# A streamed-weight kernel: the last two pieces of every slab fetched by one DMA instead of two

## The chip, the cores and the metric

The kernel runs on one core of one Trainium2 chip. The metric is the device time of one launch in microseconds (us). It is measured as a median over runs, and a further execution was recorded by the hardware profiler.

## The reference, cut to what matters

A small convolution gives a first guess `y` of 10,368 numbers (32 channels of 18 x 18, padded) for each of 32 images. Five gradient steps then fit it against a fixed matrix `W_exp` of 8,192 x 10,368 float32 numbers (340 MB). Each step reads the whole matrix, and uses it twice.

```python
def step(fy, _):
    r = flat_x - fy @ W_exp.T          # (32, 8192), first product
    e = jnp.sqrt(jnp.sum(r * r))
    grad = -(r / e) @ W_exp            # (32, 10368), second product
    return (fy - LR * grad, e)
flat_y, energies = jax.lax.scan(step, flat_y, None, length=5)
opt = flat_y.reshape(B, C_OUT, HP, HP)[:, :, P:-P, P:-P]
return opt + _conv(x, Wbyp, 0)         # and x is added at the end
```

## The kernel before

The 8,192 rows of the matrix are cut into **slabs** of 192 rows, 42 of them, and a **head** of 128 rows in front. One of the five passes over the matrix is a head and 42 slabs, 43 steps. The 10,368 columns are cut into four quarters of 2,592, and each quarter lies on 32 of the 128 partitions, so one slab gives every partition six rows (`XS`) of 2,592 columns.

A slab comes from memory in six **pieces** by columns: pieces 0 to 3 have 512 columns (12,288 B in one run for each partition, six rows of 512 floats), piece 4 has 288 (6,912 B) and piece 5 has 256 (6,144 B). Each piece is one DMA of 128 runs, issued by SyncE (SP) in `load_piece` (L209 to L211) or, for the head with four rows, `load_head` (L213 to L216). Each piece of each of the two slab buffers has a semaphore `landed[b][n]`.

For a slab four things happen in order:

- VectorE (DVE) transposes the slab in ten **chunks** (`turn`, L417 to L428), called t0 to t9 below. `PIECE_OF` says from which piece a chunk takes its columns: two chunks from each of pieces 0 to 3, t8 (nine blocks of 32 columns) from piece 4, t9 (eight blocks) from piece 5. The first chunk of a piece waits for the piece to land (L420 and L421).
- TensorE (PE) multiplies each turned chunk by the transposed guess `fT` (`product1`, L577 to L590). After t9 the sum is complete, ScalarE copies it out (L360), PE folds it over the four quarters (`fold_y`, L598), and VectorE transposes the residual into `sT` (L464).
- PE uses `sT` with the untransposed slab for the second product, `product2` for pieces 0 to 3 (L610), then `product2_last` for pieces 4 and 5 (L622). They run one step late: between chunk 0 and chunk 1 of the next slab's `product1`.
- The end of `product2` raises `main_done`, and the end of `product2_last` raises `last_done`. SP waits for `main_done` before it issues pieces 0 to 3 of the slab after the next into the freed buffer, and for `last_done` before pieces 4 and 5 (`load_slab`, L242 to L249).

The order of VectorE in a step is t0, `sT` of the slab before, t1 to t9. The order of PE is fold, chunk 0, `product2`, `product2_last`, chunks 1 to 9. At the end of a pass (`pass_end`) the gradient is moved into place and `fT` is updated while the head and the first slab of the next pass are loaded. ScalarE also loads 24 KB of `x` for each step on its own queue (`load_x`).

Of the kernel before, what the change touches and what calls it, by code (L numbers as in the profile page):

```python
# [18 lines left out]
P = 128  # L19
QUADS = 4  # L20
Q = P // QUADS
BANK = 512
# [4 lines left out]
XS = 6  # L27
ROWS = XS * Q
SLABS = DX // ROWS
HEAD_ROWS = DX - SLABS * ROWS  # L30
HEAD_XS = HEAD_ROWS // Q
QUARTER = DY // QUADS
BLOCKS = QUARTER // Q
BUFS = 2
# [5 lines left out]
HALVES = [288, 256]  # L40
WIDTHS = [BANK] * 4 + HALVES
STARTS = [sum(WIDTHS[:n]) for n in range(6)]
PIECES = len(WIDTHS)
assert sum(WIDTHS) == QUARTER

CHUNKS = 10
PIECE_OF = [0, 0, 1, 1, 2, 2, 3, 3, 4, 5]
CHUNK_AT = [0, 8, 16, 24, 32, 40, 48, 56, 64, 73, BLOCKS]
# [10 lines left out]
F0_PARTS = [slice(0, 2 * BANK), slice(2 * BANK, QUARTER)]  # L59


def build(nc, x_in, w_conv_in, w_pieces, w_left, w_right, head_pieces, head_left, head_right, out):
    xn_dram = nc.dram_tensor("xn_scratch", (B, DX), F32, kind="Internal").ap()
    f_dram = nc.dram_tensor("f_scratch", (B, DY), F32, kind="Internal").ap()
    res_dram = nc.dram_tensor("res_scratch", (B, C * HW), F32, kind="Internal").ap()
# [1 line left out]
    with ExitStack() as ctx:  # L67
        def sb(name, shape):
            return ctx.enter_context(nc.sbuf_tensor(name, shape, F32))

        def sem(name):
            return ctx.enter_context(nc.semaphore(name))

        slabs = sb("slab", [P, BUFS * XS * QUARTER])
# [5 lines left out]
        rest = [slabs[:, i * REST:(i + 1) * REST] for i in range(BUFS)]  # L80
# [35 lines left out]
        room, at = wT[:, CHUNK_AT[8] * ROWS:], 0  # L116
# [48 lines left out]
        x_zeroed = sem("x_zeroed")  # L165
        g_zeroed = sem("g_zeroed")

        landed = [[sem(f"landed{b}_{n}") for n in range(PIECES)] for b in range(BUFS)]
        x_landed = [sem(f"x_landed{b}") for b in range(BUFS)]
        t_ready = sem("t_ready")  # L170
        t_used = sem("t_used")
# [18 lines left out]

        block = ctx.enter_context(nc.Block())

        def piece_of(p, b, n, xs=XS):

            if xs == HEAD_XS:

                at = XS * (STARTS[4] - BANK) if n == 4 else xs * (STARTS[4] if n == 5 else STARTS[n])
                assert n == 4 or at + xs * WIDTHS[n] <= XS * (STARTS[4] - BANK)
                return rest[b][:, at:at + xs * WIDTHS[n]]
            if n == 0:  # L200
                return first_piece[(b - p) % 2]
            return rest[b][:, XS * (STARTS[n] - BANK):XS * (STARTS[n] + WIDTHS[n] - BANK)]

        def chunk_of_wT(n, xs):
            return wT[:, CHUNK_AT[n] * ROWS:CHUNK_AT[n] * ROWS + (CHUNK_AT[n + 1] - CHUNK_AT[n]) * xs * Q]

        @block.sync
        def _(sp):
            def load_piece(m, p, b, n):  # L209
                source = w_pieces[m - 1, n] if n < 4 else (w_left, w_right)[n - 4][m - 1]  # L210
                nc.sync.dma_start(piece_of(p, b, n), source).then_inc(landed[b][n], 16)  # L211

            def load_head(p, b):  # L213
                for n in range(PIECES):
                    source = head_pieces[0, n] if n < 4 else (head_left, head_right)[n - 4][0]
                    nc.sync.dma_start(piece_of(p, b, n, HEAD_XS), source).then_inc(landed[b][n], 16)  # L216

            for k in range(QUADS):
                sp.dma_start(x_raw[k * C:(k + 1) * C].rearrange("p (i s) -> p i s", s=HW), x_images[k]
                             ).then_inc(x_loaded, 16)  # L220
            load_head(0, 0)
            for n in range(3):
                load_piece(1, 0, 1, n)
            for h in range(2):
                sp.wait_ge(conv_relu, QUADS + 2 * h)
                if h == 1:
                    sp.wait_ge(relu_dve, 2)
                for r in range(QUADS):
                    sp.dma_start(f_images[r, h], f0_pad[r * C:(r + 1) * C, h::2]).then_inc(f0_stored, 16)
            sp.wait_ge(f0_stored, 16 * 2 * QUADS)  # L230
            for part, cols in enumerate(F0_PARTS):
                for q in range(2):
                    sp.dma_start(f0_rows[q * Q:(q + 1) * Q, cols], f_quarters[q][:, cols]).then_inc(f0_loaded[part], 16)
            sp.wait_ge(res_done, QUADS)
            for k in range(QUADS):
                sp.dma_start(res_images[k], x_raw[k * C:(k + 1) * C].rearrange("p (i s) -> p i s", s=HW)
                             ).then_inc(res_stored, 16)

            sp.wait_ge(f_ready, 6)
            sp.wait_ge(xn_stored, 16 * QUADS)  # L240

            def load_slab(m, S, p, b):  # L242

                sp.wait_ge(main_done, S - 1)
                for n in range(4):
                    load_piece(m, p, b, n)
                sp.wait_ge(last_done, S - 1)
                for n in range(4, PIECES):
                    load_piece(m, p, b, n)  # L249

            for p in range(PASSES):
                first, b = p * STEPS, p % 2
                if p > 0:

                    sp.wait_ge(main_done, first - 1)
                    sp.wait_ge(last_done, first - 1)
                    load_head(p, b)
                    load_piece(1, p, 1 - b, 0)

                    sp.wait_ge(main_done, first)  # L260
                for n in range(1 if p > 0 else 3, 4):
                    load_piece(1, p, 1 - b, n)
                if p > 0:
                    sp.wait_ge(last_done, first)
                for n in range(4, PIECES):
                    load_piece(1, p, 1 - b, n)
                if p == 0:
                    sp.wait_ge(res_stored, 16 * QUADS)
                load_piece(2, p, b, 0)

                sp.wait_ge(main_done, first + 1)
                for n in range(1, 3):
                    load_piece(2, p, b, n)
                sp.wait_ge(last_done, first + 1)
                for n in range(3, PIECES):
                    load_piece(2, p, b, n)
                load_slab(3, first + 3, p, 1 - b)
                with sp.Fori(0, SLABS // 2 - 2) as i:
                    for j in range(2):
                        load_slab(i * 2 + (4 + j), i * 2 + (first + 4 + j), p, (b + j) % 2)  # L280
                load_slab(SLABS, first + SLABS, p, b)

            sp.wait_ge(main_done, PASSES * STEPS - 1)
            sp.wait_ge(last_done, PASSES * STEPS - 1)
            for q in range(QUADS):
                sp.dma_start(res_end[q * Q:(q + 1) * Q], res_quarters[q]).then_inc(res_back, 16)
            sp.wait_ge(summed, 1)
            for q in range(QUADS):
                sp.dma_start(out_quarters[q], result[q * Q:(q + 1) * Q]).then_inc(out_stored, 16)
            sp.wait_ge(out_stored, 16 * QUADS)  # L290
# [88 lines left out]
        def _(dve):  # L379
# [37 lines left out]
            def turn(p, S, n, b, loads, xs=XS, free=False):  # L417

                piece = PIECE_OF[n]
                if STARTS[piece] == CHUNK_AT[n] * Q:  # L420
                    dve.wait_ge(landed[b][piece], loads * 16)  # L421
                if not free:

                    dve.wait_ge(t_used, S * CHUNKS + (n + 1 - CHUNKS))  # L424
                at, blocks = CHUNK_AT[n] - STARTS[piece] // Q, CHUNK_AT[n + 1] - CHUNK_AT[n]
                to = chunk_of_wT(n, xs).rearrange("p (i x d) -> p x i d", x=xs, d=Q)
                of = piece_of(p, b, piece, xs).rearrange("p (x i a) -> p x i a", x=xs, a=Q)[:, :, at:at + blocks]
                nc.vector.transpose(to, of).then_inc(t_ready, 1)  # L428

            for n in range(EARLY):  # L430
                turn(0, 0, n, 0, 1, HEAD_XS, free=True)
# [10 lines left out]
            for n in range(EARLY, EARLY + 2):  # L442
                turn(0, 0, n, 0, 1, HEAD_XS, free=True)
# [9 lines left out]
            for n in range(EARLY + 2, CHUNKS):  # L453
                turn(0, 0, n, 0, 1, HEAD_XS, free=True)
# [280 lines left out]
```

## Time and profile before

| | |
|---|---|
| median of 3 runs | 4151.89 us (4151.77 to 4152.57) |
| profiled execution, its time | 4150.45 us |
| profiled execution, its span | 4148.7 us, 1.75 us less than its time |
| PE busy | 3955.5 us (95%) |
| VectorE busy | 3809.8 us (92%) |
| data moved | 1713.55 MB, mean 413 GB/s |
| SP's DMA queue, share of 16 engines' span that packets took | 98.7% |
| pieces 0 to 3 | 840 issues of 1,536 KB |
| piece 4 (`w_left`) | 210 issues of 864 KB, 19.5 us from issue to landing |
| piece 5 (`w_right`) | 210 issues of 768 KB, 20.9 us from issue to landing |

The shares are means over the launch. Three of them stand above 90%, so which one sets the time is only to be read from the order of events within a slab. The time from issue to landing contains the wait behind what was issued earlier on the same queue. The granted TensorE clock was 0.997 over the span.

### The profile page before, as it was taken

What the parts mean: (1) busy time and instruction counts of PE and PEld (TensorE: products, weight loads), DVE (VectorE), ACT (ScalarE), POOL (GpSimd) and SP (SyncE); (2) the same over time, 40 slices, a digit from 0 to 9 for tenths busy, and PEclk for the clock granted to TensorE, in tenths of its full rate; (3) what the DMA queues carried; (4) which work ended last, traced back from release to release, by engine and by line L of the source; (5) the groups of instructions that cost most, each with busy time, mean ns of one, the idle gap of its engine ahead of it and who ended that gap; (6) DMA issues with size and microseconds to landing.
All of it is one profiled execution on the core that took longest, in us unless ns stands there. A gap on an engine that the chain in (4) does not pass through costs nothing.

```text
span 4148.7 us, 190196 instructions
## 1 busy us (share of the span) xinstructions
PE 3955.5 (95%) x88180; PEld 2540.2 (61%) x88180; DVE 3809.8 (92%) x2486; ACT 210.6 (5%) x661; POOL 7.3 (0%) x13
## 2 busy tenths in 40 slices
PE   6999999999999999999999999999999999999998
PEld 4666666656666666566666665666666566666665
DVE  6999999999999999999999999999999899999997
ACT  0000000000000000000000000000000000000000
POOL 0000000000000000000000000000000000000000
PEclk9999999999999999999999999999999999999999
DMA  8999999999999999999999999999999999999997
GB/s 325 418 423 423 422 423 422 423 388 420 423 422 423 422 423 422 385 423 423 423 423 423 422 414 392 423 423 423 422 423 422 408 397 423 423 422 423 422 423 295
DMA packets 201550, 1713.55 MB, mean 413 GB/s; under 512 B 24720, under 2 KB 35824, under 8 KB 91120
## 3 DMA queue, kind: packets, MB, share of 16 engines
q1 hardware_dynamic: 189664, 1704.96, 98.7%
q10 hardware_dynamic: 11792, 7.13, 0.6%
q8 instruction: 84, 1.38, 0.1%
q14 instruction: 10, 0.08, 0.0%
HBM read 1707.52 MB, written 4.47 MB: 413 GB/s over the span
## 4 chain that ended last, share of the span: by engine, by line
PE 45%; DMA 42%; DVE 10%; issue 2%; SPq 0%; DVEq 0%; ACT 0%; ACTq 0%
DMA slab<-w_pieces 41%; PE bank L610 33%; DVE wT L428 9%; PE bank L587 9%; PE bank L622 2%; PE bank L598 1%; PE bank L558 0%; DVE fT L499 0%; SPq L211 0%; DVEq L424 0%; ACT y_sb L360 0%; DMA slab<-f_scratch 0%; DMA slab<-x 0%; PE bank L662 0%; DVE wT L506 0%
## 5 line engine op out<-in xcount | busy, mean ns | idle before, releaser
L428 DVE STREAM_TRANSPOSE wT<-slab 128x1536 f32<-128x1536 f32 (+2 forms) x2150 | 3669.9, 1755 | 248.8 <-DMA slab<-w_pieces 245.2
L587 PE MATMUL bank<-wT,fT 128*32 128x192 f32 (+1 forms) x34830 | 1617.7, 327 | 110.3 <-DVE wT L428 95.1
L587 PEld LDWEIGHTS bank<-wT,fT 128*32 128x32 f32 x34830 | 1124.5, 110 | 601.0 <-DVE wT L428 226.7
L610 PE MATMUL bank<-slab,sT 32*32 32x512 f32 x40960 | 1416.5, 597 | 13.6 <-issue 10.2
L610 PEld LDWEIGHTS bank<-slab,sT 32*32 32x32 f32 x40960 | 757.0, 103 | 543.8 <-issue 274.4
L622 PE MATMUL bank<-slab,sT 64*64 64x256 f32 (+1 forms) x10240 | 668.9, 394 | 1.8 <-issue 1.8
L622 PEld LDWEIGHTS bank<-slab,sT 64*64 64x64 f32 x10240 | 460.2, 133 | 277.0 <-issue 178.7
L360 ACT ACTIVATE y_sb<-bank 128x192 f32<-128x192 f32 (+1 forms) x215 | 70.9, 330 | 3463.5 <-PE bank L587 3463.5
L598 PE MATMUL bank<-y_sb,fold_to 128*128 128x192 f32 (+1 forms) x860 | 196.3, 351 | 26.5 <-ACT y_sb L360 1.1
L598 PEld LDWEIGHTS bank<-y_sb,fold_to 128*128 128x128 f32 x860 | 133.3, 189 | 106.8 <-ACT y_sb L360 106.8
L464 DVE STREAM_TRANSPOSE sT<-bank 128x384 f32<-128x384 f32 (+1 forms) x215 | 117.2, 545 | 37.5 <-PE bank L598 37.2
L363 ACT ACTIVATE squares<-sT 128x384 f32<-128x384 f32 (+1 forms) x215 | 111.9, 521 | 383.6 <-DVE sT L464 383.6
L574 PE MATMUL bank<-x_rows,minus_fold 128*32 128x192 f32 (+1 forms) x430 | 104.6, 325 | 2.5 <-DVE bank L451 2.5
L574 PEld LDWEIGHTS bank<-x_rows,minus_fold 128*32 128x32 f32 x430 | 47.2, 110 | 25.3 <-issue 3.4
L363 ACT ACTIVATION_READ_ACCUMULATOR squares<-sT (+1 forms) x215 | 40.1, 187 | 0.0
L558 PE MATMUL bank<-wT,squares 32*32 32x256 f32 x576 | 17.8, 533 | 10.9 <-issue 7.3
L499 DVE SCALAR_TENSOR_TENSOR fT<-bank,e_col,fT 128x512 f32<-128x512 f32 (+2 forms) x30 | 18.2, 649 | 7.9 <-PE bank L662 7.9
L558 PEld LDWEIGHTS bank<-wT,squares 32*32 32x32 f32 x576 | 11.6, 124 | 16.2 <-issue 14.1
L488 DVE STREAM_TRANSPOSE wT<-bank 128x512 f32<-128x512 f32 x20 | 12.5, 680 | 7.1 <-PE bank L610 7.1
L438 DVE TENSOR_SCALAR wT<-bank 128x256 f32<-128x256 f32 x2 | 0.8, 422 | 17.3 <-PE bank L558 17.3
L543 PE MATMUL bank<-gn_mv,slab 128*128 128x16 f32 x2 | 0.6, 368 | 11.8 <-DVE gn_mv L396 11.8
L393 DVE BATCH_NORM_STATS2 gn<-slab 128x6 f32<-128x256 f32 x8 | 2.7, 411 | 5.7 <-DMA slab<-x 5.7
(49 smaller groups left out, 60.9 us busy)
## 6 DMA issues: line engine op xcount, KB each, us to landing
slab<-w_pieces SPq DMA_DIRECT2D x840, 1536.0 KB, 12.7
slab<-w_left SPq DMA_DIRECT2D x210, 864.0 KB, 19.5
slab<-w_right SPq DMA_DIRECT2D x210, 768.0 KB, 20.9
slab<-head_pieces SPq DMA_DIRECT2D x20, 1024.0 KB, 10.2
x_rows<-xn_scratch ACTq DMA_DIRECT2D x210, 24.0 KB, 5.4
slab<-head_left SPq DMA_DIRECT2D x5, 576.0 KB, 13.3
slab<-head_right SPq DMA_DIRECT2D x5, 512.0 KB, 14.0
f_scratch<-wT SPq DMA_DIRECT2D x8, 162.0 KB, 5.0
```

What stands on the lines that cost most here:

```text
L360: nc.scalar.activation(y_sb[:, 0:xs * Q], y_bank[b][:, 0:xs * Q], ACT.Copy).then_inc(y_copied, 1)
L363: nc.scalar.activation(squares[:, 0:xs * 2 * B], sT[:, 0:xs * 2 * B], ACT.Square, accum_out=energy[:, bass.ds(m, 1)]).then_inc(squared, 1)
L428: nc.vector.transpose(to, of).then_inc(t_ready, 1)
L464: nc.vector.transpose(sT[:, 0:cols], y_bank[b][:, 0:cols]).then_inc(s_ready, 1)
L488: nc.vector.transpose(gT[:, q * BANK:(q + 1) * BANK], g_bank[q][:, :]).then_inc(g_turned, 1)
L499: nc.vector.scalar_tensor_tensor(here, g_bank[n][:, 0:cols], e_col[:, 3:4], here, ALU.mult, ALU.add).then_inc(f_ready, 1)
L558: last = nc.tensor.matmul(banks[4 * h + k][r * C:(r + 1) * C, 0:HW], w_conv[rows, t, :], padded[rows, 2 * r + h, kh:kh + H, kw:kw + H], st ...
L574: nc.tensor.matmul(y_bank[b][0:B, 0:xs * Q], minus_fold[:, :], x_rows[:, b, 0:xs * Q], start=True, stop=False)
L587: done = nc.tensor.matmul(y[k * B:(k + 1) * B], fT[:, block * B:(block + 1) * B], turned[:, i * rows:(i + 1) * rows], start=(0 < block < Q ...
L598: last = nc.tensor.matmul(to[:, half], fold_to[:, half].rearrange("p q b -> p (q b)"), y_sb[:, 0:xs * Q], start=True, stop=True)
L610: last = nc.tensor.matmul(g_bank[q][n * B:(n + 1) * B, :], sT[rows, at:at + B], piece_of(p, b, n, xs)[rows, x * BANK:(x + 1) * BANK], star ...
L622: last = nc.tensor.matmul(g_bank[4 + pair][2 * h * B:2 * (h + 1) * B, 0:HALVES[h]], sT[rows, 2 * x * B:2 * (x + 1) * B], piece_of(p, b, 4 ...
```

## The change

Pieces 4 and 5 of a slab lie one behind the other for each partition, in memory as in the buffer, and one DMA fetches both: 128 runs of 13,056 B (the head's 8,704 B). A slab has five issues instead of six and five semaphores for each buffer. The columns keep their order, 288 first, 256 behind, and `piece_of` still gives each of the two to its consumers. The matrix is laid out in this form on the host (`w_rest`, `head_rest`). Chunk t8 waits for the common landing. Chunk t9 waits for no landing any more. The head's piece 4, which before had a place of its own in the buffer, lies in front of its piece 5.

```diff
+LOADS = 5
-        landed = [[sem(f"landed{b}_{n}") for n in range(PIECES)] for b in range(BUFS)]
+        landed = [[sem(f"landed{b}_{n}") for n in range(LOADS)] for b in range(BUFS)]
+        def load_of(p, b, n, xs=XS):
+            if n < 4:
+                return piece_of(p, b, n, xs)
+            if xs == HEAD_XS:
+                return rest[b][:, xs * STARTS[4]:xs * QUARTER]
+            return rest[b][:, XS * (STARTS[4] - BANK):]
...
             def load_piece(m, p, b, n):
-                source = w_pieces[m - 1, n] if n < 4 else (w_left, w_right)[n - 4][m - 1]
-                nc.sync.dma_start(piece_of(p, b, n), source).then_inc(landed[b][n], 16)
+                source = w_pieces[m - 1, n] if n < 4 else w_rest[m - 1]
+                nc.sync.dma_start(load_of(p, b, n), source).then_inc(landed[b][n], 16)
...
                 sp.wait_ge(last_done, S - 1)
-                for n in range(4, PIECES):
+                for n in range(4, LOADS):
                     load_piece(m, p, b, n)
...
                 piece = PIECE_OF[n]
-                if STARTS[piece] == CHUNK_AT[n] * Q:
+                if STARTS[piece] == CHUNK_AT[n] * Q and n < CHUNKS - 1:
                     dve.wait_ge(landed[b][piece], loads * 16)
```

On SP, the last slab of a pass and the head of the next (names: `w_left` and `w_right` are pieces 4 and 5, sizes are partitions x floats), before:

```order
L211 DMA slab<-w_pieces 128x3072 [waits main_done]
L211 DMA slab<-w_pieces 128x3072 x3
L211 DMA slab<-w_left 128x1728 [waits last_done]
L211 DMA slab<-w_right 128x1536
L216 DMA slab<-head_pieces 128x2048 [waits last_done,main_done]
L216 DMA slab<-head_pieces 128x2048 x3
L216 DMA slab<-head_left 128x1152
L216 DMA slab<-head_right 128x1024
```

and with the change:

```order
L217 DMA slab<-w_pieces 128x3072 [waits main_done]
L217 DMA slab<-w_pieces 128x3072 x3
L217 DMA slab<-w_rest 128x3264 [waits last_done]
L222 DMA slab<-head_pieces 128x2048 [waits last_done,main_done]
L222 DMA slab<-head_pieces 128x2048 x3
L222 DMA slab<-head_rest 128x2176
```

The waits on SP stand where they stood; one issue behind each `last_done` is gone.

On VectorE, the chunks t6 to t9 of a slab of buffer 0 and the `sT` behind them, before:

```order
L428 STREAM_TRANSPOSE wT<-slab 128x6x8x32 [waits t_used,landed0_3]
L428 STREAM_TRANSPOSE wT<-slab 128x6x8x32 [waits t_used]
L428 STREAM_TRANSPOSE wT<-slab 128x6x9x32 [waits t_used,landed0_4]
L428 STREAM_TRANSPOSE wT<-slab 128x6x8x32 [waits t_used,landed0_5]
L464 STREAM_TRANSPOSE sT<-bank 128x384 [waits y_folded]
```

and with the change:

```order
L434 STREAM_TRANSPOSE wT<-slab 128x6x8x32 [waits t_used,landed0_3]
L434 STREAM_TRANSPOSE wT<-slab 128x6x8x32 [waits t_used]
L434 STREAM_TRANSPOSE wT<-slab 128x6x9x32 [waits t_used,landed0_4]
L434 STREAM_TRANSPOSE wT<-slab 128x6x8x32 [waits t_used]
L470 STREAM_TRANSPOSE sT<-bank 128x384 [waits y_folded]
```

The transposes keep their order and size. `landed0_4` now counts the landing of both pieces, so the landing of piece 5 is waited for one transpose earlier, at t8.

## Rows read from the trace of the kernel before

**Rows 1.** The page: span, busy times, and the queue of SP's transfers.

```profile
span 4148.7 us, 190196 instructions
...
PE 3955.5 (95%) x88180; PEld 2540.2 (61%) x88180; DVE 3809.8 (92%) x2486; ACT 210.6 (5%) x661; POOL 7.3 (0%) x13
...
q1 hardware_dynamic: 189664, 1704.96, 98.7%
```

**Rows 2.** Timeline of VectorE in mid-pass: start, duration, count, idle before and its releaser.

```profile
1006.29 1.78 DVE L428 STREAM_TRANSPOSE wT<-slab 128x1536 f32<-128x1536 f32 x1 [0.74 <-DMA slab<-w_pieces]
...
1013.81 3.44 DVE L428 STREAM_TRANSPOSE wT<-slab 128x1536 f32<-128x1536 f32 x2 [0.30 <-DMA slab<-w_pieces]
1017.49 6.96 DVE L428 STREAM_TRANSPOSE wT<-slab 128x1536 f32<-128x1536 f32 x4 [0.25 <-DMA slab<-w_pieces]
1025.21 1.78 DVE L428 STREAM_TRANSPOSE wT<-slab 128x1536 f32<-128x1536 f32 x1 [0.76 <-DMA slab<-w_pieces]
1026.92 0.54 DVE L464 STREAM_TRANSPOSE sT<-bank 128x384 f32<-128x384 f32 x1
...
1032.75 3.44 DVE L428 STREAM_TRANSPOSE wT<-slab 128x1536 f32<-128x1536 f32 x2 [0.31 <-DMA slab<-w_pieces]
1036.44 6.96 DVE L428 STREAM_TRANSPOSE wT<-slab 128x1536 f32<-128x1536 f32 x4 [0.26 <-DMA slab<-w_pieces]
```

**Rows 3.** The same timeline in narrow windows: t7 with t8, then t9.

```profile
1019.20 3.59 DVE L428 STREAM_TRANSPOSE wT<-slab 128x1536 f32<-128x1536 f32 x2
...
1022.72 1.74 DVE L428 STREAM_TRANSPOSE wT<-slab 128x1536 f32<-128x1536 f32 x1
```

**Rows 4.** Timeline of SP's issues there: start, duration, count.

```profile
1000.49 0.33 SPq L211 DMA_DIRECT2D slab<-w_right  x1
1015.78 1.88 SPq L211 DMA_DIRECT2D slab<-w_pieces  x4
```

**Rows 5.** DMA issues: count, KB, us to landing; that of 1000.49, then all.

```profile
slab<-w_right SPq DMA_DIRECT2D x1, 768.0 KB, 20.9
...
slab<-w_pieces SPq DMA_DIRECT2D x840, 1536.0 KB, 12.7
...
x_rows<-xn_scratch ACTq DMA_DIRECT2D x210, 24.0 KB, 5.4
```

**Rows 6.** The chain that ended last, there: start, us, what ran.

```profile
1015.78 9.29 DMA slab<-w_pieces
...
1025.10 0.07 DVEq L424
1025.17 0.05 issue
...
1034.71 9.29 DMA slab<-w_pieces
```

**Rows 7.** Timeline of PE in the same stretch.

```profile
1018.59 5.71 PE L587 MATMUL bank<-wT,fT 128*32 128x192 f32 x130
1024.51 0.86 PE L587 MATMUL bank<-wT,fT 128*32 128x192 f32 x16 [0.20 <-DVE wT L428]
...
1025.81 0.92 PE L598 MATMUL bank<-y_sb,fold_to 128*128 128x192 f32 x4
1027.05 0.98 PE L587 MATMUL bank<-wT,fT 128*32 128x192 f32 x16 [0.32 <-DVE wT L428]
```

**Rows 8.** The chain shortly after the start of the second pass.

```profile
932.65 0.92 PE bank L598 x4
...
951.03 0.92 PE bank L598 x4
```

**Rows 9.** Waits over the whole run: us in total, times, longest.

```profile
DVE wT L428 <- DMA slab<-w_pieces: 245.2, 560, 2.6
```

**Rows 10.** Timelines of VectorE and PE in the last step of the first pass.

```profile
844.69 6.96 DVE L428 STREAM_TRANSPOSE wT<-slab 128x1536 f32<-128x1536 f32 x4 [0.26 <-DMA slab<-w_pieces]
...
846.77 6.36 PE L587 MATMUL bank<-wT,fT 128*32 128x192 f32 x146
```

More of the change, by code:

```diff
@@ L59, with build @@
 F0_PARTS = [slice(0, 2 * BANK), slice(2 * BANK, QUARTER)]
-def build(nc, x_in, w_conv_in, w_pieces, w_left, w_right, head_pieces, head_left, head_right, out):
+def build(nc, x_in, w_conv_in, w_pieces, w_rest, head_pieces, head_rest, out):
     xn_dram = nc.dram_tensor("xn_scratch", (B, DX), F32, kind="Internal").ap()
@@ L191, in build @@
         block = ctx.enter_context(nc.Block())
+        def load_of(p, b, n, xs=XS):
[4 more added lines that the diff above has]
+            return rest[b][:, XS * (STARTS[4] - BANK):]
         def piece_of(p, b, n, xs=XS):
             if xs == HEAD_XS:
-                at = XS * (STARTS[4] - BANK) if n == 4 else xs * (STARTS[4] if n == 5 else STARTS[n])
-                assert n == 4 or at + xs * WIDTHS[n] <= XS * (STARTS[4] - BANK)
-                return rest[b][:, at:at + xs * WIDTHS[n]]
+                return rest[b][:, xs * STARTS[n]:xs * (STARTS[n] + WIDTHS[n])]
             if n == 0:
@@ L209, in load_piece @@
             def load_piece(m, p, b, n):
-                source = w_pieces[m - 1, n] if n < 4 else (w_left, w_right)[n - 4][m - 1]
-                nc.sync.dma_start(piece_of(p, b, n), source).then_inc(landed[b][n], 16)
+                source = w_pieces[m - 1, n] if n < 4 else w_rest[m - 1]
+                nc.sync.dma_start(load_of(p, b, n), source).then_inc(landed[b][n], 16)
             def load_head(p, b):
-                for n in range(PIECES):
-                    source = head_pieces[0, n] if n < 4 else (head_left, head_right)[n - 4][0]
-                    nc.sync.dma_start(piece_of(p, b, n, HEAD_XS), source).then_inc(landed[b][n], 16)
+                for n in range(LOADS):
+                    source = head_pieces[0, n] if n < 4 else head_rest[0]
+                    nc.sync.dma_start(load_of(p, b, n, HEAD_XS), source).then_inc(landed[b][n], 16)
             for k in range(QUADS):
@@ L264, in _ @@
                     sp.wait_ge(last_done, first)
-                for n in range(4, PIECES):
+                for n in range(4, LOADS):
                     load_piece(1, p, 1 - b, n)
@@ L274, in _ @@
                 sp.wait_ge(last_done, first + 1)
-                for n in range(3, PIECES):
+                for n in range(3, LOADS):
                     load_piece(2, p, b, n)
@@ L709, in by_quarter @@
         return (np.ascontiguousarray(main.reshape(slabs, 4, P, xs * BANK)),
-                np.ascontiguousarray(rows[..., STARTS[4]:STARTS[5]].reshape(slabs, P, xs * HALVES[0])),
-                np.ascontiguousarray(rows[..., STARTS[5]:].reshape(slabs, P, xs * HALVES[1])))
+                np.concatenate([rows[..., STARTS[4]:STARTS[5]].reshape(slabs, P, xs * HALVES[0]),
+                                rows[..., STARTS[5]:].reshape(slabs, P, xs * HALVES[1])], axis=2))
     w = np.asarray(L0_conv_W_exp)
-    w_pieces, w_left, w_right = by_quarter(w[HEAD_ROWS:], XS)
-    head_pieces, head_left, head_right = by_quarter(w[:HEAD_ROWS], HEAD_XS)
+    w_pieces, w_rest = by_quarter(w[HEAD_ROWS:], XS)
+    head_pieces, head_rest = by_quarter(w[:HEAD_ROWS], HEAD_XS)
     arrays = {
@@ L723 @@
         "w_pieces": w_pieces,
-        "w_left": w_left,
-        "w_right": w_right,
+        "w_rest": w_rest,
         "head_pieces": head_pieces,
-        "head_left": head_left,
-        "head_right": head_right,
+        "head_rest": head_rest,
     }
```

## The prediction, made before the changed kernel ran

> **What bounds the kernel now.** I read the page first. PE is busy 95% of the span, VectorE 92%, and the packets of SP's queue fill 98.7% of the time of the 16 DMA engines [rows 1]. Three numbers that high do not say which one sets the time, so I went to one slab in mid-pass.
>
> There the chain of waits is a loop: SP issues at 1015.78, piece 0 lands 9.29 us later, VectorE turns it, PE runs the second product, and its end lets SP issue again at 1034.71 [rows 6]. The period is 34.71 - 15.78 = 18.93 us. It looks like a latency loop through all engines, and the next question is whether the 9.29 us are transfer or queue. Piece 5 of the slab before was issued at 1000.49 and landed 20.9 us later, at 1021.39 [rows 4, 5]. So when SP issues at 1015.78, the queue still holds work for 1021.39 - 15.78 = 5.6 us, and piece 0 follows directly behind it: 1015.78 + 9.29 = 1025.07, which is 3.68 us after piece 5. The next rows give 3.69 us as the transfer time of such a piece. The queue never runs dry; an issue that came up to 5.6 us later would change nothing. The loop closes only on paper, and **the rate of the DMA queue is the bound** here.
>
> The engines agree. VectorE waits for a landing three times in a slab, at t0, t4 and t6 [rows 2], and PE waits for VectorE before chunk 9 [rows 7]. The run has 560 waits of this kind [rows 9], so some 560 / 3 = 187 of the 215 steps (head or slab) are of this sort. The other 28, five or six around each start of a pass, go by PE: from fold to fold 951.03 - 932.65 = 18.38 us [rows 8], with VectorE or PE as the limit and DMA engines idle at times.
>
> **The change part by part.** *One issue less for a slab.* The bytes are the same, so the gain is what an issue costs beyond its bytes. To find it I compare stretches of the queue. From t4's start to t6's (both wait for a landing in the same manner) one piece of 1,536 KB is moved: 17.49 - 13.81 = 3.68 and 36.44 - 32.75 = 3.69 us [rows 2, 5]. Between the landing that releases t6 and the landing of the next piece 0, three issues are moved: pieces 4, 5 and 0. Piece 0 landed at 1025.07 and 1044.00 (issue plus 9.29) [rows 6], t6 started at 1017.49 and 1036.44 [rows 2], so 7.57 us on average from t6's start, plus the time w from the landing to t6's start. For t0 this time is 1025.21 - 1025.07 = 0.14 us, of which 0.07 is a queue operation ahead of it [rows 2, 6]. For t6 it is not shown: at least the 0.05 of plain issue, at most the 0.14. I take 0.11, nearer to the t0 row. Then the three issues take 7.57 + 0.11 = 7.68, and pieces 4 and 5 together 7.68 - 3.69 = 3.99 us. Their 1,632 KB, moved at the rate of a 1,536 KB piece, would take 3.69 x 1632 / 1536 = 3.92 us. The second issue costs 0.07 us; with w at its ends 0.01 to 0.10.
>
> A second estimate: the slab has 18.93 us; four pieces (14.76) and the merged rest (3.92) leave 0.25 for the 24 KB of `x` [rows 5] and the one extra issue. By bytes the `x` rows take 3.69 x 24 / 1536 = 0.06; if their own issue costs as much as any other, an issue costs (0.25 - 0.06) / 2 = 0.09. The `x` rows are short and may cost more, so I stay with 0.07 and keep 0.03 to 0.09 for the range. Sum: 187 x 0.07 = **13.1 us** less (5.6 to 16.8). The steps that go by PE gain nothing: there the transfers have time to spare.
>
> The Trainium skill (DMA: Bandwidth & Descriptors, Anatomy of one DMA) gives every DMA a fixed cost of about 2.0 us, most of it the receipt of the last write; saved once for each of 187 slabs, that would be some 370 us. The trace disagrees with that use of it: three issues pass in 7.68 us, and three times 2.0 would leave 1.7 us for 3,168 KB. The receipt lies beside the next transfer, and only a small rest of an issue stands in the queue.
>
> *The wait moves from t9 to t8.* Today t7 starts at 1019.20, and t9 at 1022.72. Two transposes in a row start 3.44 - 1.74 = 1.70 us apart, so t8 starts at 1020.9 [rows 2, 3]. With the change it waits for piece 5's bytes, landed at 1021.39, and starts 0.14 later, at 1021.53: **0.65 us later**. What is queued behind it on VectorE are t9, then t0 of the next slab. t9 ends at 1022.72 + 1.74 + 0.65 = 1025.11, and t0 starts at 1025.21 today, held by piece 0's landing [rows 2, 3]. So t0 is just not touched, with 0.1 us to spare.
>
> Who waits for t9: PE's chunk 9, which starts at 1024.51 today and then at 1025.16; then the copy and the fold, which ends at 1025.81 + 0.92 + 0.65 = 1027.38 instead of 1026.73 [rows 7]. `sT` started at 1026.92, held by t0 on VectorE; it will start at about 1027.45, and end at 1028.0 [rows 2]. PE's chunk 0 has its last block behind `sT`: it ended at 1027.05 + 0.98 = 1028.03 [rows 7], and now its last 0.12 us come after 1028.0, so `product2` starts 0.2 us later. That makes `main_done` and SP's issue 0.2 us later, which the 5.6 us of queue hide. VectorE had waited 0.30 us for t4 and 0.25 for t6 [rows 2], which take up the half microsecond that `sT` came late. PE had waited 0.20 us before chunk 9 and will wait longer there. In mid-pass the delay costs **nothing**; without the cover of the queue it would cost up to 0.65 us a slab.
>
> At the end of a pass nothing is queued behind. In the last step t9 ends at 844.69 + 6.96 = 851.65, and PE gets to chunk 9 at 846.77 + 6.36 x 130 / 146 = 852.43 [rows 10]: 0.78 us of cover for 0.65 of delay. But the 0.2 us by which `product2` starts later in that step are on PE's way to the end. I put 0.25 for each of five passes: **1.2 us** more (0 to 0.9 each, the upper end if chunk 9 waits too).
>
> Sum: -13.1 + 1.2 = -11.9 us. The profiled execution took 4150.45 us (span 4148.7 [rows 1]), 1.4 below the median of the runs; the difference is applied to the median: 4151.89 - 11.9 = **4140.0 us**.
>
> **The rivals.** *A (little saved, "same").* Of the cost of an issue only the low end goes away, 0.03 us: the 13,056 B run costs the engine nearly what the two runs did. Then 187 x 0.03 = 5.6 less, 1.2 more: 4147.5. For it: w is not shown, and at its low end even less remains. Against it: the second estimate gives more, not less. The Trainium skill (DMA: Bandwidth & Descriptors, Why small descriptors are slow) speaks for it: about three cycles of overhead for a packet, and joining runs is worth it only up to 256 B; three cycles on a 6,144 B run of 192 beats are 1.5%, by estimate 0.03 us of piece 5's transfer. The rows of mid-pass put the likelier value at twice that.
>
> *B (the run is cut again).* The change doesn't do what it says for the engines: a run longer than the 12,288 B that the trace shows is split into two packets. Then nothing is saved and the 1.2 us remain: 4153. Against it: nothing in the rows shows a cut, and the step beyond 12,288 B is only 6%.
>
> *C (slower).* The delay of t8 falls into PE's loop. PE needs 18.38 us a step when nothing holds it [rows 8]; if chunk 9 has to wait 0.65 us in each step and the following work is pushed as a whole, the step becomes 19.03 instead of 18.93, and 187 x 0.10 = 19 us are lost: 4171. It decides from the point where VectorE ends t9 so late that the waits before t4 and t6 (0.55 us together) no longer absorb it: an additional 0.1 us at t8, for instance a longer time from landing to start. Against it: t8 depends on the landing alone, which comes at the rate of the queue, and PE's start of chunk 9 then also follows the queue.
>
> **How the numbers follow.** The forecast, with an issue's cost of 0.05 to 0.09 us, gives 4136 to 4144: chance 0.70. A: 0.15 (4144 to 4149). B: 0.08 (4150 to 4154). C: 0.07 (4160 to 4171). A measurement of this kernel can tell about 0.2%, 8.3 us, from no change, so the line for faster is 4143.6; the forecast lies below it but for a small part, which A makes up at its edge. Faster 0.71, same 0.22, slower 0.07. The range starts at 0.09 a slab and no loss at the ends (4135) and takes in A, up to 4149; B and C are left out, with the 0.15 that they hold.
>
> **What would show it.** In the changed kernel: 18.86 us from t0 to t0 in mid-pass; 3.92 us for the merged transfer (t6's start to t0's start about 0.07 shorter, 7.65 instead of 7.72); a wait of about 0.65 us before t8, where there was none; t0 still waiting for its piece, but only 0.1 us or less; `sT` idle before it for half a microsecond; waits before t4 and t6 shorter than 0.3; and still over five microseconds of queue at each issue. Steps of 18.38 us after the start of a pass stay as they are. The prediction is wrong if the period of mid-pass does not fall (A, B), or if it rises with PE waiting before chunk 9 and without a wait for piece 0 (C).

## The result, and the profile after

| | before | changed |
|---|---|---|
| median, runs of the first comparison | 4152.35 us (18 runs) | 4142.62 us (18 runs) |
| ratio, 95% interval | | 0.9979 (0.9973 to 0.9985) |
| profiled execution, its time | 4150.45 us | 4140.39 us |

By the ratio the change takes away 8.7 us (6.2 to 11.2), 0.21%. The forecast was 11.9 us less, 4140.0, with 4135 to 4149 as its range.

The page of the changed kernel: span, busy time, SP's queue, and the shares of the chain that ended last (compare [rows 1]).

```profile
span 4138.6 us, 189387 instructions
...
PE 3995.1 (97%) x88180; PEld 2541.7 (61%) x88180; DVE 3832.9 (93%) x2486; ACT 210.5 (5%) x661; POOL 7.3 (0%) x13
...
q1 hardware_dynamic: 158704, 1704.95, 98.4%
...
PE 73%; DVE 12%; DMA 7%; issue 5%; ACT 2%; SPq 0%; DVEq 0%; ACTq 0%
...
slab<-w_rest SPq DMA_DIRECT2D x210, 1632.0 KB, 20.7
```

The bytes are the same, with 30,960 packets fewer: 27,520 of data (128 for each of 210 slabs and 5 heads) and 3,440 of under 512 B (16 for each of the 215 issues that are gone). The last chain line is the one to be careful with: before, transfers were 42% of the chain, now they are 7%. Read alone, it says that the kernel has become bound by PE. The rows of mid-pass say otherwise. VectorE there (compare [rows 2]; start, duration, count, idle before and its releaser):

```profile
999.40 5.50 DVE L434 STREAM_TRANSPOSE wT<-slab 128x1728 f32<-128x1728 f32 x3 [0.48 <-PE bank L593]
1005.36 0.58 DVE L470 STREAM_TRANSPOSE sT<-bank 128x384 f32<-128x384 f32 x1 [0.45 <-PE bank L604]
1005.86 11.91 DVE L434 STREAM_TRANSPOSE wT<-slab 128x1536 f32<-128x1536 f32 x7
1018.26 5.49 DVE L434 STREAM_TRANSPOSE wT<-slab 128x1728 f32<-128x1728 f32 x3 [0.49 <-PE bank L593]
1024.21 0.58 DVE L470 STREAM_TRANSPOSE sT<-bank 128x384 f32<-128x384 f32 x1 [0.46 <-PE bank L604]
1024.72 11.90 DVE L434 STREAM_TRANSPOSE wT<-slab 128x1536 f32<-128x1536 f32 x7
1037.09 5.50 DVE L434 STREAM_TRANSPOSE wT<-slab 128x1728 f32<-128x1728 f32 x3 [0.48 <-PE bank L593]
```

and SP's issues there (compare [rows 4]):

```profile
1016.28 0.33 SPq L217 DMA_DIRECT2D slab<-w_rest  x1
1032.05 1.88 SPq L217 DMA_DIRECT2D slab<-w_pieces  x4
```

The group of three is t8, t9 and t0 of the next slab, without a gap that the row shows; the group of seven is t1 to t7. The one wait for data that these rows show is now ahead of t8, 0.48 us, and the profile puts it down to PE. But the common issue left at 1016.28, and 20.7 us later is 1036.98; t8 starts 0.11 us after that. It waits for the landing. The other semaphore of t8, `t_used`, counts every chunk that PE finishes, so PE's newest chunk always looks like the one that released it, although the chunk that t8 needs was done a step earlier. t0 still starts 0.14 us after its own piece has landed, as before. The step takes (1037.09 - 999.40) / 2 = 18.84 us, before it took 18.92. From t0 to t0, as a mean over slabs 8 to 37 of all five passes (150 steps), it is 18.83 us for 18.91; below this is called the mean step.

PE in the same stretch (compare [rows 7]):

```profile
1021.95 0.86 PE L593 MATMUL bank<-wT,fT 128*32 128x192 f32 x16 [0.24 <-DVE wT L434]
...
1023.26 0.92 PE L604 MATMUL bank<-y_sb,fold_to 128*128 128x192 f32 x4
1024.11 1.26 PE L593 MATMUL bank<-wT,fT 128*32 128x192 f32 x16
1025.29 6.58 PE L616 MATMUL bank<-slab,sT 32*32 32x512 f32 x192
```

Chunk 0 of the next slab (1024.11) now begins as soon as the fold leaves PE, and `product2` follows at 1025.29. Before, it started here:

```profile
1027.95 6.57 PE L610 MATMUL bank<-slab,sT 32*32 32x512 f32 x192
```

In both kernels that is 0.50 us after the end of `sT` (1026.92 + 0.54 = 1027.46 before [rows 2], 1024.21 + 0.58 = 1024.79 now): the last block of chunk 0 waits for `sT` (`with_s` in `product1`), and `product2` stands behind it. Counted from the landing of the slab's last piece, `product2` starts after 1027.95 - 1021.39 = 6.56 us before and 1025.29 - (1018.26 - 0.11) = 7.14 us now; over the 150 steps the difference is 0.57 us.

SP's issue at 1032.05 finds a queue that holds work until 1036.98: 4.9 us, where it was 5.6. That is still enough: piece 0 lands 3.69 us after the last piece of the slab before it, within 0.03 us in each of the 150 steps, in both kernels. The landings also show the saved issue itself: from the landing of piece 3 to that of the slab's last piece it takes 3.99 us before and 3.92 now, as means.

### The profile page after: what moved, and what is told of

Its sections match the earlier page's. It is cut to its first block, busy times and chain, and to the rows that moved or that the text cites. A ratio compares the mean times of both kernels' runs of the same rounds, so it can differ in the third digit from the quotient of the medians.

```text
span 4138.6 us, 189387 instructions
## 1 busy us (share of the span) xinstructions
PE 3995.1 (97%) x88180; PEld 2541.7 (61%) x88180; DVE 3832.9 (93%) x2486; ACT 210.5 (5%) x661; POOL 7.3 (0%) x13
## 2 busy tenths in 40 slices
DMA packets 170590, 1713.54 MB, mean 414 GB/s; under 512 B 21280, under 2 KB 32384, under 8 KB 32640
## 4 chain that ended last, share of the span: by engine, by line
PE 73%; DVE 12%; DMA 7%; issue 5%; ACT 2%; SPq 0%; DVEq 0%; ACTq 0%
PE bank L616 31%; PE bank L593 23%; PE bank L628 14%; DVE wT L434 12%; DMA slab<-w_rest 7%; PE bank L604 4%; ACT y_sb L366 2%; PE bank L564 0%; DVE fT L505 0%; DMA slab<-f_scratch 0%; PE bank L668 0%; DMA slab<-x 0%; DVEq L525 0%; SPq L217 0%; DVE wT L512 0%
## 5 line engine op out<-in xcount | busy, mean ns | idle before, releaser
L593 PE MATMUL bank<-wT,fT 128*32 128x192 f32 (+1 forms) x34830 | 1671.3, 327 | 60.3 <-DVE wT L434 46.6
L616 PE MATMUL bank<-slab,sT 32*32 32x512 f32 x40960 | 1415.3, 597 | 11.9 <-issue 8.5
## 6 DMA issues: line engine op xcount, KB each, us to landing
slab<-w_rest SPq DMA_DIRECT2D x210, 1632.0 KB, 20.7
```

Source lines behind the costliest of these rows:

```text
L593: done = nc.tensor.matmul(y[k * B:(k + 1) * B], fT[:, block * B:(block + 1) * B], turned[:, i * rows:(i + 1) * rows], start=(0 < block < Q ...
L616: last = nc.tensor.matmul(g_bank[q][n * B:(n + 1) * B, :], sT[rows, at:at + B], piece_of(p, b, n, xs)[rows, x * BANK:(x + 1) * BANK], star ...
```

## The experiments

Each ratio is against the kernel before on the same chip; differences in us are the ratio's, with the ends of its 95% interval. The theory at their start: an issue costs 0.07 us in the queue, and the later wait of t8 costs something where passes begin or end. Rivals: the gain belongs to the 128 longer runs, not to the issue; the later wait costs in every slab; PE has become the bound.

### The change once more, and its wait alone

```diff
 # e2: six issues as before
+                if n == CHUNKS - 2:
+                    dve.wait_ge(landed[b][PIECES - 1], loads * 16)   # t8 waits for piece 5; t9 for none
```

> The changed kernel once more, beside the next three on one chip. If the gain is the cost of one issue (0.07 us in the queue for each slab in mid-pass, 187 slabs), less a cost at the starts and ends of passes of 1 to 4 us: 9 to 12 us less than before. If the first comparison owed part of its gain to chance: between 0 and 6 us less.

> Six issues as before, but t8 waits for the landing of piece 5 and t9 for none: the later wait alone, without the saved issue. My prediction's step (covered in mid-pass, 0.25 us at each end of a pass): 1 us more than before, 18.9 us from t0 to t0 as before. If the later wait costs more at the starts of the passes, where the changed kernel's trace lost some 4 us: 3 to 5 us more. If it pushes PE's loop (rival C): 19 us more, 19.0 us a slab.

The change again: 4142.15 us, ratio 0.9976 (0.9967 to 0.9985), 10.0 us less (6.2 to 13.7). The wait alone: 4156.68 us, ratio 1.0012 (1.0003 to 1.0021), 5.0 us more (1.2 to 8.7). In mid-pass of the wait alone VectorE shows

```profile
1002.09 3.64 DVE L430 STREAM_TRANSPOSE wT<-slab 128x1728 f32<-128x1728 f32 x2 [0.62 <-PE bank L589]
...
1008.05 0.58 DVE L466 STREAM_TRANSPOSE sT<-bank 128x384 f32<-128x384 f32 x1 [0.39 <-PE bank L600]
...
1021.02 5.42 DVE L430 STREAM_TRANSPOSE wT<-slab 128x1728 f32<-128x1728 f32 x3 [0.65 <-PE bank L589]
1026.97 0.58 DVE L466 STREAM_TRANSPOSE sT<-bank 128x384 f32<-128x384 f32 x1 [0.54 <-PE bank L600]
```

with 18.93 us from t8 to t8, and 18.92 from `sT` to `sT`, the period of before. The mean step is 18.91 us, that of before. The wait costs nothing there, yet the launch is longer. So the loss lies at the ends or starts of passes. Together, by these ratios, the saved issues bring about 10.0 + 5.0 = 15 us, and the wait takes a third of that back. Both intervals are wide; the traces below show 13.5 us saved and 2.5 given back in the changed kernel.

### Runs or issues

```diff
 # e3: the changed kernel, the memory image of the common piece with a gap in the middle of each row
+                    nc.sync.dma_start(to.rearrange("p (h c) -> p h c", h=2), w_rest[m - 1][:, :, 0:XS * 272]
+                                      ).then_inc(landed[b][n], 16)
 # e4: the kernel before, piece 5 in two issues with a semaphore each
+                    for h in range(2):
+                        nc.sync.dma_start(piece_of(p, b, n)[:, h * half:(h + 1) * half], w_right[m - 1, h]
+                                          ).then_inc(landed[b][5 + h], 16)
```

> One issue for pieces 4 and 5 as in the change, but each partition's 13,056 B come from memory as two runs of 6,528 B with a gap between them. If the cost of an issue is that of its 128 runs (eight on each engine): only the completion of one issue is saved, the queue takes 3.98 us for the two instead of 3.92, and the time is 0 to 3 us below before. If the cost belongs to the issue and not to its runs: the same 9 to 12 us below before as the change.

> The kernel before, with piece 5 in two issues of 384 KB (runs of 3,072 B); t9 waits for both, and nothing waits earlier or later than before otherwise. If an issue costs 0.07 us in the queue whatever its size: 18.97 us a slab instead of 18.90, and 13 us more. If only long runs gain, or the gain came from the later wait: within 3 us of before.

Two runs in one issue: 4141.61 us, ratio 0.9978 (0.9969 to 0.9987), 9.1 us less, the same as the change. Its page counts the additional runs (26,880 more packets than in the changed kernel, whose page has 170590), and its t8 rows are 18.83 us apart:

```profile
DMA packets 197470, 1713.54 MB, mean 414 GB/s; under 512 B 21280, under 2 KB 32384, under 8 KB 86400
```

```profile
998.81 5.51 DVE L438 STREAM_TRANSPOSE wT<-slab 128x1728 f32<-128x1728 f32 x3 [0.48 <-PE bank L597]
...
1017.64 5.50 DVE L438 STREAM_TRANSPOSE wT<-slab 128x1728 f32<-128x1728 f32 x3 [0.49 <-PE bank L597]
...
1036.47 5.50 DVE L438 STREAM_TRANSPOSE wT<-slab 128x1728 f32<-128x1728 f32 x3 [0.47 <-PE bank L597]
```

Seven issues: 4165.55 us, ratio 1.0034 (1.0022 to 1.0046), 14 us more (9 to 19), which is 14.1 / 187 = 0.075 us a slab. From t0 to t0:

```profile
1008.65 1.78 DVE L440 STREAM_TRANSPOSE wT<-slab 128x1536 f32<-128x1536 f32 x1 [0.80 <-DMA slab<-w_pieces]
...
1027.61 1.78 DVE L440 STREAM_TRANSPOSE wT<-slab 128x1536 f32<-128x1536 f32 x1 [0.79 <-DMA slab<-w_pieces]
```

18.96 us; the mean steps are 18.98 us with seven issues and 18.83 with two runs, around the 18.91 of before. An issue more costs what an issue less brings, and cutting the runs inside an issue costs nothing that the time shows. The gain of the change is the issue, not the 13,056 B in one run. What in an issue takes the 0.07 us, no run shows; and the runs of the halved piece are 3,072 B, shorter than the 6,528 B tried here, so a part of its price may be theirs. The Trainium skill (DMA: Bandwidth & Descriptors, Why small descriptors are slow) holds that joining runs is worth it only up to 256 B. The trace agrees with that for these runs of 6 KB: what the change saved is something else.

### Fewer bytes

```diff
 # e5: in load_slab
+                if n == 4 and short:
+                    to, source = to[:, 0:XS * 384], source[:, 0:XS * 384]
```

> The changed kernel, but for 40 of the 42 slabs of a pass the common issue of pieces 4 and 5 brings 9,216 B of each partition's 13,056 B (the remaining columns are those of an earlier slab, a part of the computation that is left out for the measurement). 6.2% fewer bytes. If the DMA queue is the bound in mid-pass, as I hold: the steps fall to PE's own 18.4 us instead of 18.82, and the time by some 70 to 80 us, to about 4070. If the chain of the changed kernel's page, which shows PE, VectorE and nearly no DMA, means that these engines now set the time: no change against the changed kernel, 4142.

4097.67 us (2 runs), ratio 0.9872 (0.9854 to 0.9890), 53 us less than before, and 44 less than the change. PE's 73% of the chain did not make it the bound: it does the same work here, in less time. But the step did not come down to 18.4 either. SP's issues are 18.60 us apart ((1041.28 - 985.48) / 3):

```profile
985.48 2.14 SPq L220 DMA_DIRECT2D slab<-w_pieces  x4
988.56 0.45 SPq L220 DMA_DIRECT2D slab<-w_rest  x1
1003.86 1.88 SPq L220 DMA_DIRECT2D slab<-w_pieces  x4
...
1041.28 0.85 SPq L220 DMA_DIRECT2D slab<-w_pieces  x2
```

The chain, and the landing of the issue at 988.56:

```profile
1003.86 9.01 DMA slab<-w_pieces
```

```profile
slab<-w_rest SPq DMA_DIRECT2D x1, 1152.0 KB, 19.2
```

The last issue of the slab lands at 988.56 + 19.2 = 1007.76, piece 0 of the next at 1003.86 + 9.01 = 1012.87, 5.1 us later, although it takes 3.69 to move. So it landed 1.4 us later than behind a full queue, and that with 3.9 us of work ahead of it when the issue came. This step is one of the longer ones: over the 150 steps piece 0 lands 3.7 to 7.0 us after the last piece of the slab before, 4.6 in the middle. Nor did all engines stand still: from 1000 to 1600 us packets took 0.99 of the engines' time, but moved 403 GB/s where the changed kernel moves 424. The queue's stock is no slack one for one: 4.9 us keep the transfers in step in the changed kernel, 3.9 did not here. Of the 5.6 us that the prediction counted as cover, a good part is needed by the issue itself. What needs this lead was not tried.

### The x rows

```diff
 # e6: on the changed kernel; e7: on the kernel before
+            def load_pair(m):
+                nc.scalar.dma_start(x_rows[0:B, 0:2, :].rearrange("p j s -> p (j s)"),
+                                    xn_dram[:, bass.ds(m * ROWS + (HEAD_ROWS - ROWS), 2 * ROWS)]).then_inc(x_landed[0], 16)
```

> The changed kernel, with the 24 KB of x for two slabs fetched by one issue (32 runs of 1,536 B for every second slab instead of 32 of 768 B for each). If an issue costs 0.07 us in the queue whatever its runs are, half an issue less for a slab is 0.035 us, and 187 slabs give 6 to 7 us more gain: 4135, or 16 us below before. If runs of 768 B cost beyond their bytes too: up to 0.07 us a slab, 13 us more, 4129. If the x rows are hidden in the queue: 4142 as the change.

> The kernel before with x fetched for two slabs by one issue, and pieces 4 and 5 in two issues as before. Nothing that VectorE waits for comes later. By the same working 6 to 13 us below before, without the 3 to 5 us that the later wait costs. If x is hidden: the same as before.

ScalarE also issues them behind its wait for `sT` now, no longer ahead of it. With the change 4140.18 us, ratio 0.9970 (0.9960 to 0.9980), not to be told from the change alone (mean step 18.82 us for 18.83); on the kernel before 4152.23 us, ratio 0.9999 (0.9990 to 1.0008): nothing. Three t0 rows of the latter:

```profile
1003.69 1.78 DVE L428 STREAM_TRANSPOSE wT<-slab 128x1536 f32<-128x1536 f32 x1 [0.77 <-DMA slab<-w_pieces]
...
1022.75 1.78 DVE L428 STREAM_TRANSPOSE wT<-slab 128x1536 f32<-128x1536 f32 x1 [0.76 <-DMA slab<-w_pieces]
...
1041.53 1.78 DVE L428 STREAM_TRANSPOSE wT<-slab 128x1536 f32<-128x1536 f32 x1 [0.76 <-DMA slab<-w_pieces]
```

19.06 us with an x issue, 18.78 without, and the mean is the 18.92 of before; over the 150 steps the two kinds take 19.04 and 18.76. The 48 KB cost 0.28 us, so 24 KB cost 0.14. The landings of before show the same: pieces 1 and 2, between which the x rows land, are 3.83 us apart, while 0 and 1 are 3.69 apart and 2 and 3 3.70. So the price of the x rows follows their bytes, and halving the number of their issues saved nothing. It is also more than twice the 0.06 us that these bytes take at the rate of a slab piece. This falls outside the theory; why a small issue of 32 rows, on ScalarE's queue, is not priced like one of 128 rows stays open.

### A second queue

```diff
 # e8: on the kernel before; e9: on the changed kernel. SP issues half 0, ScalarE half 1
+        def load_half(queue, m, p, b, n, half):
+            to, source = piece_of(p, b, n), w_pieces[m - 1, n] if n < 4 else (w_left, w_right)[n - 4][m - 1]
+            cols = to.shape[1] // 2
+            at = slice(half * cols, (half + 1) * cols)
+            queue.dma_start(to[:, at], source[:, at]).then_inc(landed[b][n], 16)
```

> The kernel before (six pieces, t8 and t9 with waits of their own); for slabs 3 to 42 of a pass each piece comes as two halves of every partition's run, one issued by SP and one by ScalarE behind the same main_done and last_done, so that two queues are filled at all times (the other slabs and the head: both halves on SP). If the 0.07 us of an issue is a gap between two issues of one queue, which packets of another queue can fill: up to 0.42 us a slab less, 18.5 us, and 40 to 80 us below before. If it is time that the engines spend on every issue, whatever its queue: twelve issues a slab instead of six, 19.3 us, and 60 to 80 us above before.

> The changed kernel (five pieces) in two halves on two queues in the same way. By the gap between issues of one queue: the transfers would allow 18.45 us a slab, and if the later t8 then closes the loop from issue to landing, as in the kernel with 6% fewer bytes (18.6 us a slab), the time is above that of the six pieces on two queues by 10 us or more, and 30 to 50 us below before. By time of the engines for every issue: 19.2 us a slab, 50 us above before.

Six pieces in two halves: 4233.2 us, ratio 1.0196 (1.0179 to 1.0213), 81 us more. Five: 4204.3 us, ratio 1.0126 (1.0109 to 1.0143), 52 us more. Both queues of the former were filled:

```profile
q1 hardware_dynamic: 202624, 908.71, 53.4%
q10 hardware_dynamic: 184592, 803.47, 46.8%
```

Six issues more in a slab cost 81.4 / (187 x 6) = 0.073 us each. Five more than the change, 52.3 + 10.0 = 62.3 us, cost 62.3 / (187 x 5) = 0.067 each. By the mean steps, 19.31 and 19.14 us, it is 0.067 and 0.062; the 187 is somewhat low here, as the starts of passes become longer too. The hoped-for gap between two issues of one queue does not exist: an issue of slab data takes the engines 0.07 us, from whichever queue. The Trainium skill (DMA: Bandwidth & Descriptors, Issuing engines are not separate DMA queues) states that queues of several issuers share the same 16 engines and that using more of them saves issue time only; both runs agree.

### Where the later wait costs

```diff
 # e10, e11, e12: six issues; VectorE's loop over slabs 2 to 41 cut into 2 to 7, 8 to 37, 38 to 41
+                for start, turns, late in ((2, 3, False), (8, 15, False), (38, 2, True)):   # e10
```

> Six issues as before; the later wait of t8 (for piece 5) only in slabs 38 to 42 of each pass. VectorE's loop over slabs is cut into three loops for this, in this kernel and the next two alike. If the cost of the later wait lies at the pass ends, where PE's chunk 0 and product2 come 0.6 us later after the last landing: 5 x 0.6 = 3 us above before. If it lies only at the starts of passes: 0 to 1 us above.

> The later wait only in slabs 1 to 7 of each pass. If the cost lies also at the starts, where the queue holds 2 to 4 us at an issue instead of 5.6 and runs dry when main_done is later: 1 to 3 us above before. If only the pass ends cost: 0 to 1 us.

> The later wait only in slabs 8 to 37 of each pass. If the queue covers it there: within 1 us of before, which also shows what the cut into three loops costs. If the later wait costs in every slab: 150 of 215 steps, 4 us or more above before.

| later wait in | median | ratio | us against before |
|---|---|---|---|
| slabs 38 to 42 of a pass | 4155.24 | 1.0007 (0.9998 to 1.0016) | +2.9 (-0.8 to +6.6) |
| slabs 1 to 7 | 4150.88 | 0.9996 (0.9987 to 1.0005) | -1.7 (-5.4 to +2.1) |
| slabs 8 to 37 | 4154.32 | 1.0001 (0.9992 to 1.0010) | +0.4 (-3.3 to +4.2) |

Each interval holds no change, so the times alone settle nothing. They stand in the order that the pass ends would give, but they add up to 1.6 us, not to 5.0. Nor can these kernels price the ends in their traces, as the ends are longer in all three of them (below).

The traces of the kernels with VectorE's loop in one are clearer. The profiled executions, all five passes together, from the starts of VectorE's transposes, in us:

| | before | later wait alone | changed |
|---|---|---|---|
| head's first transpose to t0 of slab 8 | 781.3 | 781.8 | 782.3 |
| t0 of slab 8 to t0 of slab 42 | 3213.4 | 3213.8 | 3200.0 |
| t0 of slab 42 to the next head's first transpose, in the last pass to the end of the span | 137.0 | 140.7 | 139.5 |
| span | 4148.7 | 4153.2 | 4138.6 |

The saved issues bring 13.5 us, and the later wait costs 3.7 us at the pass ends alone and 2.5 in the changed kernel; the 1 us at the starts is within what the starts differ by between executions (779 to 785 us in the kernels with one queue). The ends differ less: 136.1 to 137.0 in before, seven issues and x pairs alone, where t8 waits as before, and 139.4 to 140.8 in five executions where it waits longer (the change twice, the wait alone, two runs, the change with x pairs). Three cases don't fit and stay unexplained: 135.8 us with five pieces on two queues and 137.9 with fewer bytes, both in spite of the later wait, and 138.9 in both kernels with the loop cut and no later wait in slab 42.

Why the wait costs there is seen in the last step. `sT` and `product2`, end of the first pass, before:

```profile
835.14 0.56 DVE L464 STREAM_TRANSPOSE sT<-bank 128x384 f32<-128x384 f32 x1
...
836.20 7.59 PE L610 MATMUL bank<-slab,sT 32*32 32x512 f32 x192
```

and in the kernel with the wait alone:

```profile
834.54 0.58 DVE L466 STREAM_TRANSPOSE sT<-bank 128x384 f32<-128x384 f32 x1 [0.64 <-PE bank L600]
...
835.62 4.36 PE L612 MATMUL bank<-slab,sT 32*32 32x512 f32 x117
```

`product2` follows `sT`'s end by 0.50 us in both. Counted from t0 of slab 42 (833.44 and 832.14), it starts after 2.76 us before and 3.48 with the wait alone, and so at all five ends to 0.01 us (in the changed kernel 3.43 to 3.44). In that step nothing takes these 0.7 us up each time: the next pass starts 3.7 / 5 = 0.74 us later on average. A single end says little, as it differs by 0.1 to 1.5 us: chunk 9 waits for t9 at two of the five ends with the wait alone, at one before, and the traces also hold stalls of PE of up to a microsecond that no wait in the profile explains, in the kernel before too.

## Why the prediction was right or wrong

- **The bound.** Right: the queue's rate set the time in mid-pass, and it still does, though the chain of the changed kernel names PE. Piece 0 lands 3.69 us behind the piece before it in both, and more issues, fewer issues and fewer bytes moved the time each in its direction.
- **The cost of an issue.** Forecast 0.07 us in the queue (0.03 to 0.09), from the comparison of t4 to t6 with t6 to t0. Measured 0.062 to 0.075 in three kernels with more issues, and a mean step shorter by 0.08 us in the changed one. The 13.1 us of this term stand against 13.5 in the traces, and 15 by the ratios of the change and of its wait. The time w from landing to t6, which no row showed and for which I took 0.11 out of 0.05 to 0.14, is 0.11 by the landings of the trace: the choice was partly luck, as the ends of w alone would have given 0.01 or 0.10 for an issue. The second estimate in that paragraph, 0.09, was built on an assumption that fell: the x issue does not cost what a slab issue costs. The 2.0 us that the prediction takes from the Trainium skill (DMA: Bandwidth & Descriptors, Anatomy of one DMA) are that section's figure for issues from GpSimd; the issues here come from SP, and an issue holds the queue for 0.07 us.
- **The later wait in mid-pass.** Right in its effect (nothing; the period with the wait alone is that of before), in t8's delay (0.65 us forecast; counted from the landing of the last piece 0.63 in the change and 0.70 alone), in t0's being just not held up (0.14 us after its landing, as before), and in `sT`'s half microsecond (0.46 us idle before it).
- **The step that failed: "`product2` starts 0.2 us later".** `sT` came half a microsecond later, as forecast. But of this delay I passed on only what lay behind the old end of chunk 0, as if chunk 0 had run free of `sT` until then. It had not: `sT` already held chunk 0's last block in the kernel before, and `product2` starts 0.50 us after the end of `sT` in both kernels. So the delay of `sT` reaches `product2` and SP's issue whole, 0.57 us instead of 0.2. The queue at SP's issue shrank from 5.6 to 4.9 us, not by 0.2 but by 0.57 for the later issue and 0.08 for the work that the saved issue no longer adds. "Still over five microseconds of queue" failed with it.
- **The term that was mis-sized by it: 1.2 us for the pass ends.** It put 0.25 us at each end. In the traces the ends take 2.5 us more in the changed kernel and 3.7 with the wait alone, 0.5 to 0.7 each; the wait alone costs 5.0 us by its ratio (1.2 to 8.7). With 13.1 us of saved issues this gives -8.1 to -10.6, and the comparisons gave -8.7 and -10.0. The forecast of -11.9 was thus some 2 to 3 us too good.
- **The cover.** "An issue that came up to 5.6 us later would change nothing" is too strong. With 3.9 us of work ahead of it in the queue, a piece landed 1.4 us later than behind a full one.
- **The rivals.** A, the low end of the saving, is out: the cost is not 0.03. Its reason is out as well: two runs for each partition in one issue took the time of one. B, a run cut again: the packet count shows no cut, and a cut would have cost nothing. C: the period fell, so the delay did not go into PE's loop.

## What to carry to other kernels

In this kernel, where transfers follow each other without a gap, an issue has a price of its own beside its bytes (0.06 to 0.08 us), which a comparison of two stretches with different numbers of issues gives; merging issues earned that price, splitting them over two queues paid it twice. Price the merged landing too: follow the consumer that now waits longer through every instruction queued behind it on the engines, in their order, and ask of each what releases it today; then look for the places where nothing takes the delay up, as at the five pass ends here. When a wait has two semaphores and one of them counts often, check the releaser that the profile names against the landing time before believing it.

## What was unexpected of the hardware

- One run of 13,056 B and two of 6,528 B for each partition in the same issue took the same time (4142.15 and 4141.61 us), with 26,880 packets more.
- The 0.07 us of an issue are not filled by a second queue: 12 half issues on two queues took 4233.2 us, against 4150.6 for six on one.
- 24 KB of x in 32 rows cost 0.14 us in the queue, over twice the 0.06 us of their share by bytes, whether fetched for one slab or for two at a time.
- With 3.9 us of work ahead of a new issue in the queue, its piece landed 1.4 us later than behind a full queue; with 4.9 us it was not late.
